# Scores stages cut in two, and the steps of every engine in a new cyclic order

### What is the reference?

```python
def shift_tokens(t): a, s = split(t, 2, -1); s = pad(s, one token later)[:, :-1]; return concat([a, s], -1)

def local_attention(q, k, v):                 # 16 heads of 64, windows of 32 tokens
    bk2, bv2 = look(bk), look(bv)             # each window and the one before it: 64 keys
    mask = (it < jb) | (it > jb + w) | (jb == -1)
    sim = einsum('bhwie,bhwje->bhwij', bq, bk2) * QK_SCALE
    attn = softmax(where(mask, -max, sim), -1)
    return einsum('bhwij,bhwje->bhwie', attn, bv2)

def attn_layer(x, Wqkv, qs, ksc, Wo):
    q, k, v = split(x @ Wqkv, 3, -1)          # 128 -> 3 * 1024
    q, k = l2norm(q) * qs, l2norm(k) * ksc    # per head
    q, k = rotary(q, scale), rotary(k, 1 / scale)
    return local_attention(q, k, v) @ Wo

def ffn_layer(x, g, bln, W1, b1, W2, b2):
    a, gate = split((layernorm(x) * g + bln) @ W1 + b1, 2, -1)
    return a * gelu(gate) @ W2 + b2           # inner width 341

x = layernorm(x + linear_attention(x))        # the entry, x is (4, 256, 128)
x = layernorm(x + cross_attention(x, ctx_768))
y = x
for i in range(6):
    y = attn_layer(shift_tokens(y), ...) + y
    y = ffn_layer(shift_tokens(y), ...) + y
x = layernorm(x + y)
```

### Which lines change?

Each scores stage (one for each half of the heads) is now issued in two parts of 32 tiles, `scores(s, quarter)`. The first part waits for the inputs and the bank and writes the mask, the second sets the semaphore. A projection and, in the first half, a `turn_o` stand between the parts. The fourth weighing now follows two transpositions behind the scores instead of one; `turn`, `gates`, `values`, `third` and `turn_o` change places with projections near the weighings. The cyclic lists of all engines are cut at another point, so some lags grow by one, and the banks of the front and back pairs are handed out anew. SyncE's single `next_feed` becomes `next_expand`, `next_contract` and `next_bias`, placed with the other loads by the time at which their old contents are free.

TensorE's functions, its list and the bank list:

```diff
@@ -192,17 +192,17 @@
 
             return 4 * (u // 2) + 2 * side + u % 2
 
-        USES = [("turn_o", 2, 3, 6), ("turn", 7, 2, 0), ("project", 4, 1, 1), ("turn_o", 3, 3, 7),
-                ("project", 5, 1, 0), ("out", 0, 3, 6), ("project", 6, 1, 1), ("project", 7, 1, 0),
-                ("scores", 1, 2, 2), ("center", 0, 3, 7), ("final", 0, 4, 6), ("turn_probs", 0, 2, 1),
-                ("project", 8, 1, 0), ("project", 9, 1, 1), ("project", 10, 1, 0), ("turn_probs", 1, 2, 1),
-                ("project", 11, 1, 0), ("weigh", 0, 2, 4), ("turn_probs", 2, 2, 1), ("project", 0, 0, 0),
-                ("gates", 0, 3, 6), ("turn", 0, 1, 1), ("values", 0, 3, 7), ("weigh", 1, 2, 4),
-                ("turn", 1, 1, 0), ("project", 1, 0, 1), ("weigh", 2, 2, 4), ("third", 0, 3, 6),
-                ("turn", 2, 1, 0), ("turn_o", 0, 2, 7), ("turn", 3, 1, 1), ("project", 2, 0, 0),
-                ("project", 3, 0, 1), ("scores", 0, 1, 2), ("turn_probs", 3, 2, 0), ("contract", 0, 3, 6),
-                ("turn", 4, 1, 1), ("weigh", 3, 2, 4), ("turn", 5, 1, 0), ("turn", 6, 1, 1),
-                ("turn_o", 1, 2, 7)]
+        USES = [("turn", 4, 2, 0), ("turn", 5, 2, 1), ("weigh", 3, 3, 4), ("turn", 6, 2, 0),
+                ("turn", 7, 2, 1), ("turn_o", 1, 3, 6), ("turn_o", 2, 3, 7), ("project", 4, 1, 0),
+                ("project", 5, 1, 1), ("turn_o", 3, 3, 6), ("out", 0, 3, 7), ("project", 6, 1, 0),
+                ("project", 7, 1, 1), ("scores", 1, 2, 2), ("center", 0, 3, 6), ("final", 0, 4, 7),
+                ("project", 8, 1, 0), ("turn_probs", 0, 2, 1), ("project", 9, 1, 0), ("project", 10, 1, 1),
+                ("turn_probs", 1, 2, 0), ("project", 11, 1, 1), ("weigh", 0, 2, 4), ("turn_probs", 2, 2, 0),
+                ("project", 0, 0, 1), ("turn", 0, 1, 0), ("gates", 0, 3, 7), ("weigh", 1, 2, 4),
+                ("turn", 1, 1, 1), ("project", 1, 0, 0), ("values", 0, 3, 6), ("weigh", 2, 2, 4),
+                ("turn", 2, 1, 1), ("third", 0, 3, 7), ("turn", 3, 1, 0), ("project", 2, 0, 1),
+                ("scores", 0, 1, 2), ("project", 3, 0, 0), ("turn_o", 0, 2, 6), ("turn_probs", 3, 2, 1),
+                ("contract", 0, 3, 7)]
         LAST_LAG = 4
 
         CHUNKS = [0, 2, 1, 3, 4, 5]
@@ -776,14 +785,16 @@
                                                rope[:, t, c * CH + j * P:c * CH + (j + 1) * P], ident[:, :])
                 last.then_inc(s_turn, 1)
 
-            def scores(s, half):
-
-                pe.wait_ge(s_qkt, at(8, s, 4 * half + 3))
-                free_bank("scores", half, s)
-                for par in range(2):
+            def scores(s, quarter):
+
+                half, part = divmod(quarter, 2)
+                if part == 0:
+                    pe.wait_ge(s_qkt, at(8, s, 4 * half + 3))
+                    free_bank("scores", half, s)
+                for par in range(2 if part == 0 else 0):
                     rows = slice(64 * par, 64 * par + 64)
                     mm(PS[par][:, :], mask_rows[rows, :], mask_q[rows, :], start=True, stop=False, skip_group_check=True)
-                for j in range(GH):
+                for j in range(2 * part, 2 * part + 2):
                     hh = GH * half + j
                     for side in range(2):
                         for par in range(2):
@@ -796,7 +807,8 @@
                                 last = mm(PS[par][32 * u:32 * u + 32, end - n:end],
                                           qk_t[r:r + 64, 0, hh, w * WIN:(w + 1) * WIN], qk_t[r:r + 64, 1, hh, lo:lo + n],
                                           start=False, stop=(j == GH - 1 and side == 1 and u == 3), skip_group_check=True)
-                last.then_inc(s_scores, 1)
+                if part == 1:
+                    last.then_inc(s_scores, 1)
 
             def turn_probs(s, g):
 
@@ -932,20 +944,26 @@
                 last.then_inc(s_ffo, 1)
 
             def step(i):
+                go(turn, i, 2, 4)
+                go(turn, i, 2, 5)
+                go(weigh, i, 3, 3)
+                go(turn, i, 2, 6)
+                go(turn, i, 2, 7)
+                go(turn_o, i, 3, 1)
                 go(turn_o, i, 3, 2)
-                go(turn, i, 2, 7)
                 go(project, i, 1, 4)
+                go(project, i, 1, 5)
                 go(turn_o, i, 3, 3)
-                go(project, i, 1, 5)
                 go(out, i, 3, 0)
                 go(project, i, 1, 6)
                 go(out, i, 3, 1)
                 go(project, i, 1, 7)
-                go(scores, i, 2, 1)
+                go(scores, i, 2, 2)
                 go(center, i, 3)
                 finish(final_center, i, 4)
+                go(project, i, 1, 8)
+                go(scores, i, 2, 3)
                 go(turn_probs, i, 2, 0)
-                go(project, i, 1, 8)
                 go(variance, i, 3)
                 finish(final_variance, i, 4)
                 go(project, i, 1, 9)
@@ -957,27 +975,23 @@
                 go(weigh, i, 2, 0)
                 go(turn_probs, i, 2, 2)
                 go(project, i, 0, 0)
+                go(turn, i, 1, 0)
                 go(gates, i, 3)
-                go(turn, i, 1, 0)
-                go(values, i, 3)
                 go(weigh, i, 2, 1)
                 go(turn, i, 1, 1)
                 go(project, i, 0, 1)
+                go(values, i, 3)
                 go(weigh, i, 2, 2)
+                go(turn, i, 1, 2)
                 go(third, i, 3)
-                go(turn, i, 1, 2)
-                go(turn_o, i, 2, 0)
                 go(turn, i, 1, 3)
                 go(project, i, 0, 2)
+                go(scores, i, 1, 0)
                 go(project, i, 0, 3)
-                go(scores, i, 1, 0)
+                go(turn_o, i, 2, 0)
+                go(scores, i, 1, 1)
                 go(turn_probs, i, 2, 3)
                 go(contract, i, 3)
-                go(turn, i, 1, 4)
-                go(weigh, i, 2, 3)
-                go(turn, i, 1, 5)
-                go(turn, i, 1, 6)
-                go(turn_o, i, 2, 1)
 
             entry_tensor(pe)
             pe.wait_ge(s_const, C_LOADS)
```

SyncE:

```diff
@@ -675,16 +675,23 @@
                     sp.wait_ge(s_attn, at(1, s, 0))
                     load(layer_of(s) + 1, "wo")
 
-            def next_feed(s):
+            def next_expand(s):
                 if batch(s) == B - 1 and has_next(s):
                     sp.wait_ge(s_a01, at(1, s, 0))
                     sp.wait_ge(s_c2, at(1, s, 0))
+                    sp.wait_ge(s_g01, at(1, s, 0))
                     load(layer_of(s) + 1, "w1")
+
+            def next_contract(s):
+                if batch(s) == B - 1 and has_next(s):
                     sp.wait_ge(s_hid, at(1, s, 0))
                     sp.wait_ge(s_hid2, at(1, s, 0))
                     load(layer_of(s) + 1, "cols")
                     sp.wait_ge(s_ffo, at(1, s, 0))
                     load(layer_of(s) + 1, "w2")
+
+            def next_bias(s):
+                if batch(s) == B - 1 and has_next(s):
                     sp.wait_ge(s_x2, at(1, s, 0))
                     load(layer_of(s) + 1, "b2")
 
@@ -695,15 +702,17 @@
 
             def step(i):
                 go(next_scales, i, 0)
-                go(next_projections, i, 1, 0)
-                go(next_projections, i, 1, 1)
+                go(next_bias, i, 4)
                 go(next_projections, i, 1, 2)
+                go(next_out, i, 3)
                 go(next_projections, i, 1, 3)
                 go(next_projections, i, 1, 4)
                 go(next_projections, i, 1, 5)
-                go(next_out, i, 3)
                 go(late_values, i, 1)
-                go(next_feed, i, 3)
+                go(next_projections, i, 0, 0)
+                go(next_expand, i, 3)
+                go(next_projections, i, 0, 1)
+                go(next_contract, i, 3)
                 finish(final_store, i, 4)
 
             entry_loads(sp)
```

VectorE, the second part of its list (the first part has the stages of the new cut, ahead of `rotate` 4):

```diff
@@ -1291,27 +1310,22 @@
                 go(norm_step, i, 1, 10)
                 go(norm_step, i, 1, 11)
                 go(lowest, i, 2, 3)
+                go(evacuate, i, 2, 0)
                 go(shift, i, 2, 3)
-                go(evacuate, i, 2, 0)
                 go(rotate, i, 0, 0)
                 go(evacuate, i, 2, 1)
+                go(rotate, i, 0, 1)
                 go(hidden, i, 3)
-                go(rotate, i, 0, 1)
                 go(sums, i, 0, 0)
                 go(sums, i, 0, 1)
                 go(evacuate, i, 2, 2)
                 go(rotate, i, 0, 2)
                 go(hidden_third, i, 3)
                 go(rotate, i, 0, 3)
+                go(sums, i, 0, 2)
                 go(lowest, i, 1, 0)
                 go(add_feed, i, 3)
                 finish(final_sum, i, 3)
-                go(evacuate, i, 2, 3)
-                go(shift, i, 1, 0)
-                go(lowest, i, 1, 1)
-                go(sums, i, 0, 2)
-                go(shift, i, 1, 1)
-                go(sums, i, 0, 3)
 
             entry_vector(dve)
             dve.wait_ge(s_const, C_LOADS)
```

(40 more changed lines are left out.)

### Where does the old version spend its time?

How to read it: one execution, slowest core, us unless ns; L and a number is a source line. 1 busy time by engine, 2 the same in 40 slices (tenths; PEclk the granted TensorE clock), 3 DMA queues, 4 the chain that set the end, 5 groups by cost and what they waited for, 6 DMA issues and landing times.

```text
span 941.8 us, 36495 instructions
## 1 busy us (share of the span) xinstructions
PE 882.1 (94%) x15804; PEld 617.7 (66%) x15804; DVE 761.0 (81%) x1558; ACT 564.8 (60%) x1033; POOL 470.0 (50%) x440
## 2 busy tenths in 40 slices
PE   8767899999999999999999999999999999999985
PEld 5632466676666677676677777666667766766764
DVE  4465888988988989898888898898898898888542
ACT  3223557667667667666666765765665766755642
POOL 0146547546536546645635744743744754662400
PEclk9787999999999999999999999999999999999997
DMA  5101102301202201212201211210211210210100
GB/s 164 52 0 41 42 3 70 87 3 42 66 25 71 87 3 42 80 30 62 76 15 31 80 53 48 65 42 25 65 42 47 65 42 25 66 42 3 48 9 11
DMA packets 27327, 44.07 MB, mean 47 GB/s; under 512 B 4480, under 2 KB 15936, under 8 KB 27168
## 3 DMA queue, kind: packets, MB, share of 16 engines
q1 hardware_dynamic: 26480, 41.49, 15.5%
q10 hardware_dynamic: 688, 0.25, 0.1%
HBM read 18.84 MB, written 0.52 MB: 21 GB/s over the span
## 4 chain that ended last, share of the span: by engine, by line
PE 81%; issue 4%; DVE 4%; POOL 1%; ACT 0%; POOLq 0%; DVEq 0%
PE front L768 24%; PE front L775 9%; PE back L851 9%; PE weighed L827 8%; PE scores L796 7%; PE back L879 6%; PE front L808 5%; PE back L838 4%; PE back L931 3%; PE back L858 2%; PE scores L785 2%; PE back L872 1%; PE back L864 1%; POOL rope L1337 1%; DVE rope_b L1149 1%
## 5 line engine op out<-in xcount | busy, mean ns | idle before, releaser
L1329 POOL TENSOR_TENSOR rope<-rope,rope_b 128x512 f32<-128x512 f32 x192 | 242.2, 1272 | 159.9 <-DVE rope_b L1149 159.9
L768 PE MATMUL front<-wqkv,xk 128*128 128x512 f32 x576 | 298.6, 616 | 9.8 <-DVE rope_b L1149 8.2
L1337 POOL TENSOR_TENSOR rope<-rope,rnorm 128x512 f32<-128x512 f32 x192 | 196.2, 1043 | 45.0 <-DVE rnorm L1172 45.0
L996 ACT ACTIVATE sq<-front 128x512 f32<-128x512 f32 x192 | 114.9, 599 | 123.0 <-PE front L768 120.5
L1013 ACT COPY qk_t<-front 128x512 f32<-128x512 f32 x192 | 111.1, 592 | 96.9 <-PE front L775 96.9
L1145 DVE TENSOR_TENSOR rope<-front,rot 128x512 f32<-128x512 f32 x192 | 131.8, 686 | 42.4 <-ACT sq L996 36.3
L1126 DVE TENSOR_REDUCE ssq<-sq 128x8 f32<-128x512 f32 x192 | 127.9, 677 | 4.7 <-ACT sq L996 4.4
L1149 DVE TENSOR_TENSOR rope_b<-front,rot 128x512 f32<-128x512 f32 x192 | 130.6, 680 | 0.0
L768 PEld LDWEIGHTS front<-wqkv,xk 128*128 128x128 f32 x576 | 94.1, 193 | 54.6 <-issue 23.4
L775 PE MATMUL front<-ident,rope 128*128 128x128 f32 x768 | 114.1, 276 | 6.1 <-DVE rope_b L1149 5.2
L1350 POOL TENSOR_TENSOR rstd<-var,minus_half 128x2 f32<-128x2 f32 x24 | 17.0, 706 | 200.2 <-DVE var L1211 200.2
(11 more groups left out here) (213 smaller groups left out, 1295.9 us busy)
## 6 DMA issues: line engine op xcount, KB each, us to landing
v_late<-v SPq DMA_DIRECT2D x48, 390.0 KB, 3.7
wqkv<-in_wqkv SPq DMA_DIRECT2D x36, 256.0 KB, 2.8
v_late<-v SPq DMA_DIRECT2D x24, 130.0 KB, 3.6
wo<-in_wo SPq DMA_DIRECT2D x6, 512.0 KB, 3.9
w<-in_w SPq DMA_DIRECT2D x6, 341.0 KB, 2.9
w<-in_w SPq DMA_DIRECT2D x6, 192.0 KB, 2.5
qk_scale<-in_qk_scale SPq DMA_DIRECT2D x6, 128.0 KB, 4.3
o_t<-in_x_nb SPq DMA_DIRECT2D x2, 256.0 KB, 4.1
```

Source lines behind the costliest of these rows:

```text
L768: mm(bank[:, :], xk[:, b, t * P:(t + 1) * P], wqkv[:, c * CH:(c + 1) * CH], start=True, stop=True).then_inc(s_proj, 1)
L996: fn(sq[:, n % 4, :], bank_of("project", n)[:, :], ACT.Square).then_inc(s_sq, 1)
L1329: tt(ch, ch, rope_b[:, n % 4, :], ALU.add).then_inc(s_radd, 1)
L1337: tt(ch3, ch3, rnorm[:, t, c * HC:(c + 1) * HC].unsqueeze(2).broadcast_to([P, HC, DH]), ALU.mult).then_inc(s_rope, 1)
```

### How long did it take before?

| what | value |
|---|---|
| time, median of 3 | 940.99 us |
| the profiled execution's own time | 943.64 us |
| its span in the profile | 941.8 us |
| TensorE busy (PE) | 882.1 us, 94%, 15804 matmuls |
| weight loads (PEld) | 617.7 us, 66% |
| VectorE busy (DVE) | 761.0 us, 81% |
| ScalarE busy (ACT) | 564.8 us, 60% |
| GpSimd busy (POOL) | 470.0 us, 50% |
| instruction loading, queue q8 | 126 packets, 2.06 MB |

### Did it help?

New time over old: 0.9935, so faster.

The kernel after the change takes 935.65 us (median of 9 runs, 934.77 to 940.14), the kernel before 942.97 us (median of 9 runs, 940.45 to 946.24); the ratio is 0.9935, with a 95% interval of 0.9911 to 0.9958. The profiled execution took 934.99 us, 8.65 us less than that of before (943.64 us).

A forecast was written before the change was run, and what follows sets the result against it. TensorE was taken as the bound in the steady stretch. From 941.0 us, minus 11 for gaps, plus 2.4 for splits and 1 for new waiting, came 933.4 us, range 926 to 943.

The forecast's parts named there:

- TensorE is the bound and the gaps are instruction supply: Steady stretch: TensorE busy 706.15 of 720 us; "issue" gaps before small tiles are the instruction stream running dry in a burst.
- the 19 waits that the prediction counted: Whole kernel, waits for "issue": weighing 8.7 us in 11 gaps, scores 8.2 us in 8 gaps, 16.9 us together.
- 44 matmul records of a weighing as 44 tiles: Weighing behind a scores stage: said to stop after 44 tiles for 0.63 us.
- 11 us of gaps removed: Scores and weighings: 11 of 16.9 us of gaps go, not all, as instruction number is unchanged and weighings stay whole.
- The cut of the scores as the source of the gain: Scores stages: halving each burst with other products between, plus fourth weighing one transposition later, removes 11 us of gaps.
- 2.4 us for 48 cuts: Scores stages: 48 added splits, changes between small and large tiles, guessed at 0.05 us each, 2.4 us in all.
- 3.4 us had been set for cuts and waits: Passes: 2.4 us for 48 splits and 1 us for new waiting for ScalarE's copy over 24 passes.
- 1 us of new waiting of scores for ScalarE's copy: First half of scores: one projection, not two, after the last transposition; 1 us of new waiting over 24 passes.
- The loads' new order frees nothing: Weight loads: new order gains nothing, as no weight load stands among the waits.
- The start counted as zero: Start, bound by other engines: rotated order may shift it 1 or 2 us either way; counted zero.
- The way to slower: Gaps follow instruction rate and stay, 48 splits cost 0.1 us each, later scores delay softmax: about 947 us; slower chance 0.14.

### Why was the prediction right on the time, and wrong on several of its terms?

**The main cause.** Before the change TensorE, the bound of the kernel, stood still for 15.7 us waiting for its own instructions, in 18 gaps at the ends of 256-instruction blocks that fell among small tiles; after it, 0.7 us in 2 gaps. Together with 1.6 us of two other waits without a visible cause in the last passes, its waits for "issue" (for nothing that the profile shows) fell from 17.3 to 0.7 us. Against this stands a pass that is 0.64 us longer when it has no gap (34.32 against 33.68 us), 13.4 us over 21 passes. Over those 21 passes the losses beyond the shortest pass fell by 18.5 us, 14.6 us of them gaps and most of the other 3.9 us what goes with a gap unseen, and 5.1 us are left as gain. In the pair of profiled executions, 8.65 us apart, the first centering (the first product of a pass's feed-forward) comes 4.8 us earlier (133.64 against 138.42 us), and the stretch from the 22nd centering to the end takes 1.2 us longer.

**TensorE is the bound and the gaps are instruction supply: right.** The prediction read the waits for "issue" as the instruction stream running dry in a burst of small tiles. From gap to gap there are 252 to 256 weight loads and matmuls or a multiple of about 250.5. The fetch of the next block began 2.24 to 2.87 us before TensorE went on. In the gap looked at closely, what remained of the block was tiles that run in 1.5 us. Shifting the stream by 128 instructions moved the gaps to other passes and left 14.1 us of them. So in the kernel before it is neither data nor a chance of alignment; the full change was not run with a shifted stream. Two of the 19 waits that the prediction counted, 1.6 us, are not of this kind: they kept their lengths of 0.49 and 1.07 us in the shifted kernel. It also read 44 matmul records of a weighing as 44 tiles; they are 22, as each float32 tile leaves two records, and the sum does not use it.

**11 us of gaps removed: the direction was right, the size too small.** It was argued that whole weighings and an unchanged number of instructions would keep a third of them. 16.6 us of waits for "issue" went, 15.0 us of them at block ends. The number of instructions does not decide it: the kernels before and after have the same 31608 weight loads and matmuls. What matters is how long the rest of a block lasts once the fetch of the next has begun, and one projection or transposition group in the right place adds 0.5 to 0.9 us to it. With a transposition of 0.53 us put ahead of a scores burst, the gap in it at the same instruction shrank by 0.41 us (0.86 to 0.45 us).

**The cut of the scores as the source of the gain: wrong in this kernel.** The prediction gave the gain to the halved burst and mentioned the moved weighing in passing. With the new order and the scores stages whole, the kernel took 934.94 us (ratio to before 0.991, 0.9882 to 0.9938), as fast as the full change (0.9935, 0.9911 to 0.9958), with 4.8 us of gaps; its 21 passes took 721.35 us, 1.5 us less than with the cut. With the scores cut and the order of before, it took 956.1 us although only 1.9 us of gaps were left at block ends. The order alone removes 10.9 us of these gaps, the cut alone 13.8 us, both together 15.0 us: most gaps are removed by either. On top of the new order the cut takes away another 4.1 us and costs 0.35 us a pass, 8.4 us over 24 passes.

**2.4 us for 48 cuts: the term that was mis-sized.** It was a guess of 0.05 us for each. Half a scores stage of 32 tiles takes 0.77 to 0.78 us and the whole one 1.40 us, so a cut costs 0.15 us in the tiles. With its neighbours it costs half of the 0.35 us by which a pass with both cuts exceeds one without, 0.18 us, or 8.4 us for 48. That is not all of the underestimate. The new order without it lengthens a gap-free pass by 0.29 us (33.68 to 33.97 us), spread over transpositions, projections and the variance; the prediction had no term for that, and what causes it was not settled. Together a pass costs 0.64 us more, 15.4 us over 24 if all were alike, where 3.4 us had been set for cuts and waits. The Trainium skill, "TensorEngine Tiling (Array Packing)", section "Key Properties", says that changing the tiling mode drains the TensorE. The 0.15 us for each additional burst of 64x32 tiles agree with that.

**1 us of new waiting of scores for ScalarE's copy: did not come.** The first scores part waits for that copy once in the whole kernel, 0.7 us, as before. Other stages wait more for ScalarE: the transpositions of queries and keys 2.8 us, where it was 0.3 us, and the projections 2.5 us, where it was 1.4 us, all of it outside the 21 passes.

**The loads' new order frees nothing: right.** With the loads in their old order the kernel took 937.02 us, ratio 0.9941 (0.9917 to 0.9965), and had one gap of 0.5 us.

**The start counted as zero: too low in the profiled pair.** In the kernels with the new order the first centering starts at 133.64 to 135.66 us, in those with the old one at 136.81 to 138.51 us. Of the pair's 4.8 us, 1.4 us stand already at the first projection of the passes (56.70 against 58.09 us), up to which both kernels run the same TensorE code. From 20 to 30 and from 30 to 40 us the granted clock was 0.72 and 0.60 before, 0.80 and 0.69 after. That is no effect of the order: one kernel with the old order had its first projection at 56.65 us, one with the new order at 58.08 us. From there to the first centering the three kernels with the new order take 76.9 to 77.6 us and the five with the old one 79.8 to 80.3 us, so about 3 us come with the order. A part is only where the centering stands, behind half a scores stage and not a whole one, 0.62 us. The clock differs there too: from 70 to 80 us it was 0.50 before, its lower level of 1.2 GHz, and 0.99 after; before the drop TensorE had been busy 6.33 of 10 us in one and 6.15 of 10 us in the other.

**The way to slower.** It was put as gaps that stay while 48 cuts cost 0.1 us each. The gaps did not stay, and the cuts cost 0.18 us. What did make the cut in the old order slow, at 956.1 us, was 1.21 us more per pass, with a new wait for VectorE among it.

**Luck in the time.** 7.6 us of gain were forecast (933.4 us from 941.0 us), 7.3 us were measured (935.65 against 942.97 us), and the profiled pair differs by 8.65 us. In that pair the errors cancel. Too much was hoped for in two places: the passes give back 13.4 us where 3.4 us had been set for cuts and waits, and the end of the kernel another 2.5 us beside its waits for "issue". Too little in three: 5.6 us more of these waits went, 3.9 us of other losses over the 21 passes went too, and the start is 4.1 us shorter beside its gap. That is 12.5 us against 13.6 us. The clock has a part in it: the mean granted clock was 0.982 in the nine executions after and 0.979 in 24 executions before, and the profiled pair stands at 0.977 before and 0.986 after. At an equal clock the spans differ by less. At 0.977 they are 941.8 to 942.1 us in five executions before and 938.2 and 938.3 us in two after; at 0.986 it is 936.5 us in one before and 933.1 and 933.2 us in two after. Whether the new order raised the clock or chance did is open.

### What carries over to other kernels?

On an engine that is busy without pause, look at its waits for "issue". If they come in front of many short instructions, count the instructions between them. Distances that are all multiples of about 250 pointed to block ends of the instruction stream here, and a longer instruction placed into or just ahead of the burst, with no instruction fewer, made the gaps small. Try the reordering before cutting a burst into parts: a cut of tiles costs at each switch (0.18 us here) in every pass, a gap only where a block happens to end. Move a stage together with the lists of the engines that feed and read it. Two parts of the new order, each put alone into the old lists, ended gaps and still made the kernel slower, and both brought new waits: the feed-forward's values between two weighings 952.48 us, a later fourth weighing and output transposition 946.22 us.

### What did the runs show of the hardware that was not expected?

- The fetch of TensorE's next block of 256 instructions starts only after 18 to 120 weight loads and matmuls of the current block have run (18 cases), and TensorE went on 2.24 to 2.87 us after its start, although the packet itself took 0.93 us in the one looked at.
- A gap at a block's end costs about 0.26 us more than its idle time shows (17 gaps in 21 passes).
- A burst of 32 small float32 tiles (64 matmul records) takes 0.78 us, one of 64 tiles takes 1.40 us. A group of four transposing matmuls takes 0.44 us to the next start among large stages, 0.53 us ahead of such a burst and 0.49 us behind one.
- The granted clock in the start differs from run to run: in executions of the kernel after, the mean clock was 0.977 to 0.986 and the span 933.0 to 938.3 us.
